# Fewer row maxima in front of the first score, and a reordered start, in a two-layer cross-attention kernel

### Which function is being tuned?

```python
# x, ctx: (16, 256, 512) float32; 16 heads of 16 channels
q, k, v = Wq @ x + bq, Wk @ ctx + bk, Wv @ ctx + bv          # layer 0
attn = softmax(q * scale . k, masked keys at -inf)           # per head, 512 x 512
mean, ex2 = attn . v, attn . (v * v)
std = sqrt(relu(ex2 - mean * mean))
x = (masked_instance_norm(x) * std + mean) * mask
q, k, v = W1q @ x + b1q, W1k @ ctx + b1k, W1v @ ctx + b1v    # layer 1: one head, q and k of 32 channels
out = v . softmax(q . k) + x
```

### What does the change do?

- Batch 0 makes 16 maxima in stage -1 instead of 22. In stage 0 the first six blocks make one maximum more each, so that the lead of 22 is restored by block 6.
- Batch 1's q (two halves) moves from blocks 17 and 19 of stage -1 to blocks 0 and 2 of stage 0, behind the first score; its x is loaded in block 5 of stage -1 instead of 15.
- Batch 0's ctx_v is loaded in stage -2 instead of block 12 of stage -1; its first shift and the copies behind that stand one and two blocks sooner.
- The six k_stack copies of batch 0's second half are issued ahead of the weights and biases of v and of layer 1.
- VectorE waits for those weights at the first k2 instead of ahead of its first maximum.

```diff
--- before.py
+++ after.py
@@ -53,6 +53,9 @@
     "sqrt x": 33,
 }
 
+EARLY = {0: {"load v": -30, ("shift", 0): -5, "load shift 0": -4},
+         1: {"load q": -39, ("q", 0): -22, ("q", 1): -20}}
+
 STACK_LOADS = {0: {-36: 1, -30: 2, -28: 1, -27: 2, -26: 1, -24: 1, -23: 2, -22: 2},
                1: {-24: 1, -22: 2, -21: 1, -20: 2, -18: 1, -14: 1, -12: 2, -11: 1, -10: 1}}
 assert all(sum(_by.values()) == 4 * len(Q_PARTS) for _by in STACK_LOADS.values())
@@ -100,12 +103,14 @@
 
 def when(event, d):
 
+    if event in EARLY.get(d, ()):
+        return EARLY[d][event]
     return AT_LAST[event] if d == BATCHES - 1 and event in AT_LAST else AT[event]
 
 
 def due(b, t, event):
 
-    for d in (b - AT[event] // BLOCKS, BATCHES - 1):
+    for d in (b - AT[event] // BLOCKS, 0, 1, BATCHES - 1):
         if exists(d) and divmod(when(event, d), BLOCKS) == (b - d, t):
             return d
     return None
@@ -126,7 +131,18 @@
 
     if b >= BATCHES:
         return [("t2", due(b, m, ("t2", n)), n) for n in range(2) if due(b, m, ("t2", n)) is not None]
-    return [(kind, b + off, n) for kind, off, n in BLOCK_JOBS[m] if exists(b + off)]
+    jobs = [(kind, b + off, n) for kind, off, n in BLOCK_JOBS[m] if exists(b + off)]
+
+
+    if b == -1:
+        return [(kind, d, n) for kind, d, n in jobs if kind != "mx" or n < STEPS // 2]
+    if b == 0:
+        ahead, made = LEAD - STEPS // 2, sum(kind == "mx" for other in BLOCK_JOBS[:m] for kind, _, _ in other)
+        start, count = STEPS // 2 + made + min(m, ahead), sum(kind == "mx" for kind, _, _ in jobs)
+        maxima = iter([("mx", *divmod(n, STEPS)) for n in range(start, start + count)])
+        jobs = [next(maxima) if job[0] == "mx" else job for job in jobs]
+        return jobs + ([("mx", *divmod(start + count, STEPS))] if m < ahead else [])
+    return jobs
 
 
 def fillers(b, m):
@@ -334,11 +350,6 @@
             sp.wait_ge(maskrow_out, 16)
             load_mask_rows(0, 0, 0)
             load_first(0, 1)
-            for dst, src in ((wv_sb, wvT), (w1v_sb, w1vT), (w1q_sb, w1qT), (w1k_sb, w1kT)):
-                sp.dma_start(dst[:, :, :], src.rearrange("(c p) o -> p c o", p=P)).then_inc(weights_in, 16)
-            for dst, src in ((b1q_sb, b1q), (b1k_sb, b1k), (bv_sb, bv), (b1v_sb, b1v)):
-                sp.dma_start(dst[:, :], src).then_inc(weights_in, 16)
-
             def load_stack(d, p, half, first, count):
                 if first == 0:
                     if d < 2:
@@ -360,6 +371,12 @@
                         sp.sem_inc(turns, 1)
                     load_part(d, p, half, 1 - load // 6, load // 3 % 2, load % 3)
 
+            load_stack(0, 0, 1, 0, len(Q_PARTS) * 2)
+            for dst, src in ((wv_sb, wvT), (w1v_sb, w1vT), (w1q_sb, w1qT), (w1k_sb, w1kT)):
+                sp.dma_start(dst[:, :, :], src.rearrange("(c p) o -> p c o", p=P)).then_inc(weights_in, 16)
+            for dst, src in ((b1q_sb, b1q), (b1k_sb, b1k), (bv_sb, bv), (b1v_sb, b1v)):
+                sp.dma_start(dst[:, :], src).then_inc(weights_in, 16)
+
             def load_shift(d, p, half):
                 sp.wait_ge(*neg2.after(d, half + 1))
                 sp.sem_inc(turns, 1)
@@ -452,8 +469,10 @@
                         loaded = 0
                         for block, count in STACK_LOADS[half].items():
                             d = due_at(b, m, block)
-                            if d is not None and (d, half) != (0, 0):
-                                load_stack(d, d % 2, half, loaded, count)
+
+                            done = max((12, 6)[half] - loaded, 0) if d == 0 else 0
+                            if d is not None and count > done:
+                                load_stack(d, d % 2, half, loaded + done, count - done)
                             loaded += count
 
             iterations(sp, body)
@@ -879,7 +898,6 @@
                         .then_inc(mask_scaled, 1)
             dve.wait_ge(wq_in, 32)
             dve.wait_ge(wk_in, 32)
-            dve.wait_ge(weights_in, WEIGHTS)
 
             def shift_rows(d, half):
 
@@ -920,6 +938,8 @@
 
             def split_k2(d, ps):
 
+                if d == 0:
+                    dve.wait_ge(weights_in, WEIGHTS)
                 dve.wait_ge(*k2_hi.after(d, 1))
                 nc.vector.scalar_tensor_tensor(out=k2[32:64, :], in0=ps[32:64, :], scalar=b1k_sb[32:64, :],
                                                in1=k2[32:64, :].bitcast(fp32), op0=ALU.add, op1=ALU.subtract)\
```

### Where does the old version spend its time?

The page is one execution under the profiler, slowest core; times in us unless marked ns, Lnnn a source line. Parts: engine busy times, 40 slices in busy tenths (PEclk is TensorE's granted clock), DMA queues, the critical chain, the costliest instruction groups (busy, mean ns, idle before and its releaser), DMA issues.

```text
span 1379.2 us, 16792 instructions
## 1 busy us (share of the span) xinstructions
PE 1322.3 (96%) x5600; PEld 510.8 (37%) x5600; DVE 914.1 (66%) x1062; ACT 916.8 (66%) x1298; POOL 167.1 (12%) x124
## 2 busy tenths in 40 slices
PE   4899999999999999999999999999999999999985
PEld 1333333434343343434334333333434334343332
DVE  5765766767667676776667677666766767686333
ACT  1366677677766777676776766667676766767653
POOL 5202011110201111020110102011010111100000
PEclk7799999999999999999999999999999999999997
DMA  8635544444534454364455444445454444531220
GB/s 153 130 75 127 119 116 100 129 106 107 126 109 120 97 135 99 106 133 108 103 118 130 91 121 120 115 105 121 116 99 128 111 104 110 103 102 46 84 90 15
DMA packets 95269, 149.21 MB, mean 108 GB/s; under 512 B 19888, under 2 KB 25024, under 8 KB 95184
## 3 DMA queue, kind: packets, MB, share of 16 engines
q1 hardware_dynamic: 66752, 96.76, 31.6%
q10 hardware_dynamic: 28432, 51.39, 13.9%
HBM read 70.46 MB, written 26.25 MB: 70 GB/s over the span
## 4 chain that ended last, share of the span: by engine, by line
PE 85%; DVE 5%; ACT 4%; issue 3%; DMA 2%; SPq 1%; ACTq 0%; DVEq 0%
PE att L599 31%; PE spare L483 12%; PE ring L571 10%; PE ring L586 10%; PE spare L504 9%; PE spare L510 8%; DVE row_max L939 3%; ACT probs L640 2%; PE ring L520 2%; PE spare L543 1%; DVE stats L1021 1%; PE ring L483 1%; PE ring L510 1%; DMA b1v_sb<-b1v_dram 1%; ACT probs L688 0%
## 5 line engine op out<-in xcount | busy, mean ns | idle before, releaser
L939 DVE TENSOR_REDUCE row_max<-ring 128x2 f32<-128x1024 f32 x512 | 610.5, 1221 | 268.7 <-PE ring L586 223.1
L640 ACT ACTIVATE probs<-ring 128x1024 f32<-128x1024 f32 x512 | 506.3, 1023 | 144.5 <-PE ring L571 142.8
L599 PE MATMUL att<-probs,values 128*33 128x512 f32 x2048 | 505.3, 604 | 0.5
L586 PE MATMUL ring<-k_stack,q_stack 49*128 49x512 f32 x1024 | 230.7, 449 | 13.2 <-DVE row_max L939 7.5
L571 PE MATMUL ring<-q_stack,k_stack 51*128 51x512 f32 x1024 | 226.2, 440 | 8.2 <-DVE row_max L939 4.1
L599 PEld LDWEIGHTS att<-probs,values 128*33 128x33 f32 x2048 | 93.0, 110 | 232.4 <-issue 229.3
L586 PEld LDWEIGHTS ring<-k_stack,q_stack 49*128 49x128 f32 x1024 | 97.8, 188 | 127.1 <-issue 66.7
L571 PEld LDWEIGHTS ring<-q_stack,k_stack 51*128 51x128 f32 x1024 | 96.3, 186 | 130.4 <-issue 71.9
L837 POOL TENSOR_TENSOR split_k<-split_k 128x512 fp32r<-128x512 f32 x32 | 40.7, 1272 | 638.7 <-ACT split_k L728 638.7
L510 PE MATMUL spare<-probs2T,values 128*128 128x512 f32 x224 | 111.1, 618 | 0.2 <-issue 0.2
L726 ACT ACTIVATE split_q<-spare,bq_sb 128x512 fp32r<-128x512 f32 x30 | 20.7, 689 | 104.3 <-PE spare L483 104.3
(11 more groups left out here) (97 smaller groups left out, 1004.0 us busy)
## 6 DMA issues: line engine op xcount, KB each, us to landing
k_stack<-split_k SPq DMA_DIRECT2D x192, 128.0 KB, 4.8
q_stack<-split_q SPq DMA_DIRECT2D x192, 128.0 KB, 4.4
moments_dram<-raw SPq DMA_DIRECT2D x256, 66.0 KB
xs<-x_dram ACTq DMA_DIRECT2D x32, 512.0 KB, 4.3
ctx_v<-ctx_dram ACTq DMA_DIRECT2D x32, 512.0 KB, 4.2
ctx_k<-ctx_dram ACTq DMA_DIRECT2D x16, 512.0 KB, 8.1
mean<-moments_dram SPq DMA_DIRECT2D x32, 256.0 KB
ex<-moments_dram SPq DMA_DIRECT2D x32, 256.0 KB
```

The lines of the kernel that those rows point to most:

```text
L586: last = nc.tensor.matmul(ps[:, a, :], q_stack[o][rows, h, qb * P:qb * P + P], k_stack[o][rows, h, :], start=True, stop=True)
L599: last = nc.tensor.matmul(att[STRIP * a:STRIP * a + COLS, :], values[p][:, kb, HALF * a + h, :], probs[h % 2][:, kb, a, :], start=(kb == 0 ...
L640: nc.scalar.activation(probs[h % 2][:, kb, :, :], slot("st", b, t), ACT.Exp, scale=SCALE).then_inc(exp_done.sem, 1)
L939: nc.vector.reduce_max(row_max[:, t // 16, :, t % 16], slot("mx", d, t), axis=AX.X).then_inc(max_done.sem, 2)
```

### How fast was the old version?

| | |
|---|---|
| time, median of 3 runs | 1382.66 us (1382.13 to 1386.69) |
| profiled execution | 1381.47 us, span 1379.2 us |
| TensorE (PE) busy | 1322.3 us, 96% of the span |
| VectorE (DVE) / ScalarE (ACT) busy | 914.1 / 916.8 us, 66% each |
| 0 to 20 us: PE busy, granted clock, DMA share | 8.72 us, 0.98, 0.67 |
| 20 to 40 us | 10.36 us, 0.50, 0.97 |
| 40 to 60 us | 17.67 us, 0.84, 0.70 |
| 60 to 80 us | 17.85 us, 0.83, 0.48 |
| 80 to 100 us | 18.41 us, 1.00, 0.35 |
| 160 to 240 us (80 us) | 79.72 us, 1.00, 0.47 |
| DMA rate: highest stretches of the first 70 us, and 14 to 19 us (stack copies) | 356 to 370 GB/s, 114 GB/s |

### Did it help?

About level: a run takes 0.38% more time than it did.

The changed kernel is slower: 1388.53 us median of 12 runs (1385.83 to 1394.03), against 1383.67 us for the kernel before in the same comparison (12 runs). The ratio is 1.0038, 95% interval 1.0025 to 1.0051. The profiled execution took 1387.51 us, its span 1385.6 us.

The account below looks back on a forecast made before the run. TensorE's work was taken to set the time, so only idle or lower-clock time at the start counted: -2.9 + 5.9 - 1.5 = +1.5 us, less 1 us for idle spots, giving 1383.2 us, between 1378.5 and 1386.5.

Parts of the forecast that it names:

- The mechanism that it named: Around the first score: batch 1's q and six maxima leave TensorE's wait, which idles there instead; 5.9 us of work moves behind.
- 2.5 us of idle time that was to go: Behind the first score: 1.5 us of short idle times gone, and 1 us for batch 0 idle spots the moved work may fill.
- The first score comes 2.9 us sooner: End of the start: first score near 57.6 us, from 1.6 to 2 us kept of the removed wait and about 1 us elsewhere.
- The 1 us between the transpose and the first score: Before the first score: VectorE no longer in a 17th maximum when the transpose ends, so about 1 us of 5.85 goes.
- priced at up to 3 us: Ahead of q_stack's last parts: ctx_v and batch 1's xs add 1 MB on full DMA engines, at 350 GB/s up to 3 us.
- 1.6 to 2 us of gain: VectorE's first maximum: what remains of the 4.6 us from the removed weights wait after the sooner loads.
- Of the short idle times behind the first score some 1.5 us go: TensorE behind the first score: 1.5 us less idle, since VectorE has no backlog.
- 3.9 + 2.0 us of moved work: Behind the first score: batch 1's q, twice 1.98 us, and six maxima, three in 0.98 us, together 5.9 us of TensorE work.
- either way: Around the first score: clock at half for some us with or without the change; no difference counted.
- the 1 us that was taken off for idle spots in batch 0: Batch 0: moved work may fill idle spots, so 1 us is taken off the +1.5 us sum.

### Why was the prediction wrong?

The prediction was 1383.2 us, between 1378.5 and 1386.5, with 0.74 on no difference. The time was 1388.53 us, 0.38% above before. The mechanism that it named (work moved out of a wait that the change leaves standing) was right in direction. The step that failed is its price: it took the moved work at TensorE's own 5.9 us, less 2.5 us of idle time that was to go, against a first score 2.9 us sooner, in sum +0.5 us. Measured, the first score came 0.6 us sooner, and from there to batch 1's v (blocks 15 and 16 of stage 0) it took 8.5 us longer.

**The main cause.** The change moves batch 1's q and six of batch 0's maxima behind the first score, and the first score comes hardly sooner (59.90 us, before 60.53). With both moved back and all else of the change kept, the kernel took 0.9997 of the time before (0.9981 to 1.0014), against 1.0038 (1.0025 to 1.0051) with both moved: 5.7 us, with both intervals some 3 to 9. Their effects don't add up. With the sooner loads in all four, batch 1's v starts at 106.6 us with both in front, at 112.2 with only the maxima behind, at 114.3 with only q behind, and at 113.6 with both behind. So each move alone costs 5.6 and 7.7 us there, and both together 7.0. The ratios don't add up either: 0.9997, 1.0027 (1.0006 to 1.0048), 1.0076 (1.0050 to 1.0102) and 1.0038. The 1.0076, from six runs, is not explained by stage 0 alone: in its profiled execution, the slowest of the six, another 6.5 us were lost at a copy much later, at 174.58 us, and why is open.

With the maxima behind, blocks 0 to 5 are long because TensorE waits for VectorE and ScalarE there and does part of its work at half the clock: 22.9 us from the first score to batch 2's k (in block 5) with the sooner loads and q in front, 22.8 with q and all loads as before. With 22 maxima in front the same two kernels took 17.0 and 15.9. That is 5.9 and 6.9 us for maxima that were priced at 2.0. (In time, 16 maxima alone could not be told from noise: 0.9991, from 0.9969 to 1.0013, against 0.9984 with the wait removed alone.)

**The dependence that was missing: what hangs on q.** The prediction counted q as 3.9 us of TensorE's work. In the changed kernel q's second half, at 73.44 us, starts a chain: ScalarE's and GpSimd's split, the copies that SyncE issues in order, the last copy's 5.78 us of landing, ScalarE's splitting of batch 2's k, and one exponential, until TensorE goes on at 90.01 us. That is 16.6 us. SyncE issued nothing between 59.8 and 67.2 us, because it stood at the first copy that needs q, with k's copies behind it. In the changed kernel itself the wait at the end of the chain is short, 0.86 us for TensorE and 3.48 us for ScalarE, since the extra maxima had made block 5 late already (batch 2's k at 84.86 us, with 22 maxima in front at 80.55). With q behind and 22 maxima in front it stands bare: ScalarE idled for 5.37 us and TensorE for 3.89 us at its end. The Trainium skill says why ScalarE's exponentials could not pass the held instruction ("PSUM — Partial Sum Buffer", section "Engine vs sequencer instructions"): ScalarE's queue is strictly first in, first out. The trace agrees: the exponential of 87.67 us in that kernel follows the two instructions that had waited.

**"The first score comes 2.9 us sooner".** It came 0.6 us sooner. The 1 us between the transpose and the first score did go (55.03 to 59.90 us, 4.9 us instead of 5.85). Two readings failed. VectorE's first maximum before was at 31.74 us, not 32.88, because the chain of waits lists only its longest pieces, so the wait was worth 3.3 us and not 4.6. Removed alone, it brought the first score 3.1 us sooner. And the two loads that now run with q_stack's copies were priced at up to 3 us, which would have left 1.6 to 2 us of gain; the first maxima on TensorE moved from 27.41 to 31.14 us, 3.7 us, and with the two loads put back to their late places they came at 27.71 us. Nothing was left of the wait. q_stack's copies took 9.5 us to land (median of those issued from 10 to 35 us) instead of 7.4. The Trainium skill describes this sharing ("DMA: Bandwidth & Descriptors", section "Queues, rings and completion order"): each DMA engine goes round-robin between the queue rows that have work, packet by packet. The trace fits it, though it doesn't show the order in which packets were served: the 1.5 MB on ScalarE's queue and the copies on SyncE's were under way together, and both took longer to land (ctx_k's load 7.6 us instead of 6.2).

**"Of the short idle times behind the first score some 1.5 us go".** They grew. From the first score to batch 2's k TensorE's listed waits are 3.3 us, before 1.5. VectorE had no backlog at the first score, but with three maxima and one score in some blocks it is VectorE (1.23 us each) and then ScalarE (1.02 us an exponential) that TensorE waits for.

**"3.9 + 2.0 us of moved work".** q took 3.68 + 1.99 = 5.7 us, its first half at 1.2 GHz, after TensorE had idled for 7.0 us of the 7.3 ahead of the first score. The prediction saw the half clock "either way" and counted no difference. In sum the stretch from the first score to batch 2's k grew from 17.2 to 25.0 us: 5.7 of q, about 2.0 of maxima (estimated from three in 0.98 us), 1.8 of waits, less 1.7 us that are left over. What they are isn't shown; the kernel before had two groups of attention products there at half clock, 1.9 us longer than at full, and the changed one had none. Of the 1 us that was taken off for idle spots in batch 0, nothing is to be seen.

### What carries over to other kernels?

Work that stands in a wait is free only there. Before it is moved out, read which event ends the wait and whether that event moves too. Here it moved by 0.6 us, and 7 us of idle time took the place of the work.

Price a moved producer by the chain of those that wait for it (splits, in-order copies, buffers to be freed), not by its own duration. And where two moves touch the same stage, test them one by one and together: q put back alone gave 0.1%, which is within the noise, the maxima put back alone made it 0.4% worse, and both together gave 0.4%.

### What did the runs show of the hardware?

Runs of one kernel spread by 7 to 14 us (1382.68 to 1391.37 with the loads late again, 1377.68 to 1391.95 in 23 of the kernel before). The traces show one thing that differs between executions. With the loads late again TensorE waited for 0.67 and 0.40 us, and from 164.02 to about 174 us its work ran at 1.2 GHz (eight products of layer 1's v took 3.78 us instead of 1.99). The kernel before had the same two waits, in front of 156.40 and 157.53 us, and stayed at 2.4 GHz. That dip is worth some 4 us; what share of the spread such dips make wasn't measured. So landmarks in one stage show where time goes, if one looks out for such dips, though each is from one execution here. Totals that differ by less than some 3 us these numbers of runs don't tell apart: the intervals reach 2 to 4 us to either side.

Copies between SBUF tiles filled the DMA engines at 105 to 150 GB/s (14 to 18.5 us of the kernel before; the 114 GB/s in the table above is the rate of one piece of that stretch), where plain loads of weights and inputs reached 355 to 370 GB/s. On engines that are already full, two loads of 512 KB each held the copies back so that the first maxima, which need them, started 3.4 us later.
